# A two-layer transformer block on one core: the key layer's work moved two units ahead of the expert tiles, batches written out, another order of small loads, denominators one key tile later

## The edit

In `rope_attention` the denominators and their reciprocals stand one key tile later, and the product with them after the next pair's first key tile. In the last part the units keep their order, but each stands earlier: unit 15 is weighed at tile 14 instead of after the last tile, unit 0 of the batch after the next is multiplied after the last tile, and its predecessor's gathers move with it. The second half of the expert choice, which stood around the batch boundary, moves into the mask tiles and behind them. The statistics of the next batch are taken right after the last keys are added. The mask's first tiles are asked for before other loads, and they lie where the tile inputs lay instead of the tile outputs. The numbers of the 15 experts are read by one call instead of 15. All batches are written out; there is no loop.

```diff
-DEN_AT, K_AT, V_AT = 2, 6, (5, 7)
-RECIP_AT = (3, 4, 5, 6)
+DEN_AT, K_AT, V_AT = 3, 6, (5, 7)
+RECIP_AT = (4, 5, 6, 7)
...
-                        if kt == 7:
-                            normalise(b, t - 1)
+                    if t >= 2 and kt == 0:
+                        normalise(b, t - 2)
...
-UNIT_AT = {0: ("start", "start"), 1: ("normed", "normed"), 2: (("kt", 3), ("kt", 4)), 3: ("attended", "updated"),
-           4: ("summed", "normed2"), 5: ("routed", ("shared", 0)), 6: (("shared", 1), ("shared", 2)),
-           7: (("tile", 1), ("tile", 2)), 8: (("tile", 3), ("tile", 4)), 9: (("tile", 5), ("tile", 6)),
-           10: (("tile", 7), ("tile", 8)), 11: (("tile", 8), ("tile", 9)), 12: (("tile", 10), ("tile", 11)),
-           13: (("tile", 12), ("tile", 13)), 14: (("tile", 14), "end"), 15: ("end", "end")}
-CHOICE_AT = {("tile", 4): (0, 1, 2), ("tile", 6): (3, 4, 5), ("tile", 7): (6,), ("tile", 9): (7,)}
-LISTS_AT = {("shared", 2): (0, 0), ("shared", 3): (0, 1), ("tile", 0): (1, 0), ("tile", 2): (1, 1),
-            ("tile", 10): (2, 0), ("tile", 11): (2, 1), ("tile", 12): (3, 0), ("tile", 13): (3, 1)}
-KEYS_AT = {("shared", 3): 0, ("tile", 5): 1, ("tile", 11): 2, "end": 3}
-ACC_AT = {"context": 0, ("tile", 3): 1, ("tile", 10): 2, "end": 3}
+DOT_AT = {"normed": [(1, 1)], ("kt", 4): [(1, 2)], ("kt", 7): [(1, 3)], "normed2": [(1, 4)], "routed": [(1, 5)],
+          ("shared", 1): [(1, 6)], ("tile", 0): [(1, 7)], ("tile", 2): [(1, 8)], ("tile", 3): [(1, 9)],
+          ("tile", 5): [(1, 10)], ("tile", 7): [(1, 11)], ("tile", 8): [(1, 12)], ("tile", 10): [(1, 13)],
+          ("tile", 12): [(1, 14)], ("tile", 13): [(1, 15)], "end": [(2, 0)]}
+WEIGH_AT = {("kt", 0): (1, 1), ("kt", 6): (1, 2), "attended": (1, 3), "chosen": (1, 4), ("shared", 0): (1, 5),
+            ("shared", 2): (1, 6), ("tile", 1): (1, 7), ("tile", 3): (1, 8), ("tile", 4): (1, 9), ("tile", 6): (1, 10),
+            ("tile", 8): (1, 11), ("tile", 9): (1, 12), ("tile", 11): (1, 13), ("tile", 13): (1, 14),
+            ("tile", 14): (1, 15), "ended": (2, 0)}
+LATE_CHOICE_AT = {("kt", 1): (0,), ("kt", 2): (1,), ("kt", 3): (2,), "updated": (3, 4, 5, 6), "routed": (7,)}
+CHOICE_AT = {("tile", 4): (0, 1), ("tile", 5): (2,), ("tile", 6): (3, 4), ("tile", 7): (5,), ("tile", 9): (6,),
+             ("tile", 10): (7,)}
+SCORES_AT = {("shared", 0): (0, 0), ("shared", 1): (0, 1), ("shared", 2): (1, 0), ("shared", 3): (1, 1),
+             ("tile", 8): (2, 0), ("tile", 10): (2, 1), ("tile", 11): (3, 0), ("tile", 13): (3, 1)}
+LISTS_AT = {("shared", 1): (0, 0), ("shared", 2): (0, 1), ("shared", 3): (1, 0), ("tile", 0): (1, 1),
+            ("tile", 9): (2, 0), ("tile", 11): (2, 1), ("tile", 12): (3, 0), ("tile", 14): (3, 1)}
+ACC_AT = {"context": 0, ("tile", 1): 1, ("tile", 8): 2, ("tile", 15): 3}
+KEYS_AT = {"routed": 0, ("tile", 2): 1, ("tile", 9): 2, ("tile", 16): 3}
+KEYS_ADDED_AT = {("shared", 0): 0, ("tile", 3): 1, ("tile", 10): 2, "end": 3}
...
-        y = shared_c[:, 0:2 * DIM].rearrange("p (n s) -> p n s", n=2)
-        xs = shared_c[:, 2 * DIM:4 * DIM].rearrange("p (n s) -> p n s", n=2)
+        xs = shared_c[:, 0:2 * DIM].rearrange("p (n s) -> p n s", n=2)
+        y = shared_c[:, 2 * DIM:4 * DIM].rearrange("p (n s) -> p n s", n=2)
...
@@ sync engine, a batch
                 if keys:
-                    stop_until(sp, used, UNITS2 * b + 3 * KEY_HEADS)
-                    proj_tile(b + 1, 0)
-                    stop_until(sp, used, UNITS2 * b + 4 * KEY_HEADS)
+                    stop_until(sp, used, UNITS2 * (b + 1))
                     proj_tile(b + 1, 1)
-                if not first:
-                    wait_stored(sp, b)
                 for kt in range(KT):
                     if kt >= 2:
                         stop_until(sp, s_out, KT * b + kt - 1)
+                    elif b and kt == 0:
+                        stop_until(sp, xsT_made, TILES * b)
+                    elif b:
+                        wait_stored(sp, b)
                     sp.dma_start(mask[:, kt % 2, :], d["maskT"][kt * P:(kt + 1) * P, :]).then_inc(mask_in[kt % 2], 16)
-                    if kt == 4:
-                        if not first:
-                            stop_until(sp, moe_out, b)
-                            sp.dma_start(d["out"][b - 1], x_now[:]).then_inc(stored, 16)
-                        if keys:
-                            if first:
-                                stop_until(sp, misc_made, FIRST.made(0, ("v", KT // 2 - 1)))
-                            sp.dma_start(ctxT, d["ctxT"][b + 1]).then_inc(ctx_loaded, 16)
+                    if kt == KT - 2 and b:
+                        stop_until(sp, moe_out, b)
+                        sp.dma_start(d["out"][b - 1], x_now[:]).then_inc(stored, 16)
                 if keys:
+                    if b == 0:
+                        stop_until(sp, misc_made, FIRST.made(0, ("v", KT // 2 - 1)))
+                    sp.dma_start(ctxT, d["ctxT"][b + 1]).then_inc(ctx_loaded, 16)
...
 # gpsimd, a batch
-                if keys:
-                    for u in range(2):
-                        gather(b + 1, u)
                 norm.power(pool, 2 * b)
-                if not first:
+                gathers(b + 1, 2, 3)
+                if b:
                     results_back(b - 1)
-                if keys:
-                    for u in range(2, 5):
-                        gather(b + 1, u)
+                gathers(b + 1, 3, 6)
                 norm.power(pool, 2 * b + 1)
-                if keys:
-                    for u in range(5, 7):
-                        gather(b + 1, u)
+                gathers(b + 1, 6, 8)
                 scatter(b)
-                if keys:
-                    for u in range(7, UNITS2):
-                        gather(b + 1, u)
+                gathers(b + 1, 8, UNITS2)
+                gathers(b + 2, 0, 2)
...
 # vector engine, a batch
-                norm.statistics(dve, 2 * b, x_next)
-                if keys:
-                    for piece in range(2, 6):
-                        choose(b + 1, 1, piece)
-                point("start")
...
                 norm.apply(dve, 2 * b, x_next)
-                if keys:
-                    for piece in range(6, 8):
-                        choose(b + 1, 1, piece)
                 point("normed")
...
-                    if kt == 2 and not first:
+                    if kt == 5 and b:
                         add_results(b - 1)
...
                 route_choice(o, b)
                 if keys:
                     for n in range(2):
                         add_v_bias(o, b, n)
+                point("chosen")
                 route_places(o, b)
...
                 point("end")
                 if keys:
-                    if lists_too:
-                        for piece in range(2):
-                            choose(b + 2, 1, piece)
-                    add_keys(o, b, b + 1, XT - 1)
-                    stop_until(dve, misc_out[o.bank(("keys", XT - 1))], o.out(b, ("keys", XT - 1)))
+                    next_statistics(o, b)
+                point("ended")
+
+            def next_statistics(o, b):
+
+                stop_until(dve, misc_out[o.bank(("keys", XT - 1))], o.out(b, ("keys", XT - 1)))
+                norm.statistics(dve, 2 * (b + 1) if o is not FIRST else 0, x_next)
...
 # tensor engine, a batch
-                expert = [pe.value_load(expert_no[0:1, i:i + 1], min_val=0, max_val=MOE - 1) for i in range(TILES)]
+                _, expert = nc.values_load_multi_w_load_instructions(
+                    expert_no[0:1, 0:TILES], engines=[mybir.EngineType.PE], min_val=0, max_val=MOE - 1)
...
 # every engine
-            batch(0, True, True, first=True)
-            with pe.Fori(1, BATCH - 2) as b:
-                batch(b, True, True)
-            batch(BATCH - 2, True, False)
-            batch(BATCH - 1, False, False)
+            for b in range(BATCH):
+                batch(b)
```

More of the change, by code:

```diff
@@ L945 @@
-CHOICE_AT = {("tile", 4): (0, 1, 2), ("tile", 6): (3, 4, 5), ("tile", 7): (6,), ("tile", 9): (7,)}
-LISTS_AT = {("shared", 2): (0, 0), ("shared", 3): (0, 1), ("tile", 0): (1, 0), ("tile", 2): (1, 1),
-            ("tile", 10): (2, 0), ("tile", 11): (2, 1), ("tile", 12): (3, 0), ("tile", 13): (3, 1)}
-QUERIES_AT = {("tile", 6): 2, ("tile", 8): 3}
-KEYS_AT = {("shared", 3): 0, ("tile", 5): 1, ("tile", 11): 2, "end": 3}
-ACC_AT = {"context": 0, ("tile", 3): 1, ("tile", 10): 2, "end": 3}
+DOT_AT = {"normed": [(1, 1)], ("kt", 4): [(1, 2)], ("kt", 7): [(1, 3)], "normed2": [(1, 4)], "routed": [(1, 5)],
+          ("shared", 1): [(1, 6)], ("tile", 0): [(1, 7)], ("tile", 2): [(1, 8)], ("tile", 3): [(1, 9)],
+          ("tile", 5): [(1, 10)], ("tile", 7): [(1, 11)], ("tile", 8): [(1, 12)], ("tile", 10): [(1, 13)],
+          ("tile", 12): [(1, 14)], ("tile", 13): [(1, 15)], "end": [(2, 0)]}
@@ L953 @@
+QUERIES_AT = {"queried": (0, 1), ("tile", 6): (2,), ("tile", 8): (3,)}
+ACC_AT = {"context": 0, ("tile", 1): 1, ("tile", 8): 2, ("tile", 15): 3}
```

(154 more changed lines are left out.)

1 line of the change is left out of this document (removed).

## The computation

```python
# layer 0, attention (16 heads of 64, rotary keys)
attn = softmax(clip(einsum('bhnd,bhsd->bhns', q, k) * scale, -11.0, 11.0))
x = x + tanh(g_xattn[0]) * (einsum('bhns,bhsd->bhnd', attn, v) @ Wo + bo)
# layer 0, key layer (4 heads, 2 x 128 subkeys, TOP_K = 8); q is normalised over all batches
ts1, ti1 = top_k(s1, 16); ts2, ti2 = top_k(s2, 16)
fs, tci = top_k(ts1[..., :, None] + ts2[..., None, :], 8)
probs = softmax(fs); eidx = i1 * 128 + i2
hg = H_all[eidx]                                   # H_all = gelu(latents @ W1)
act = gelu(einsum('nhkf,nf->nhk', hg, x_proj)) * probs
x = x + tanh(g_ffn[0]) * (einsum('nhk,nhkf->nf', act, hg) @ Wv / 4)
# layer 1, attention without softmax, one head of 256
logits = relu(qp @ kp.T) / sqrt(256) + mask        # qp, kp, vp = relu(. @ W + bias)
x = x + tanh(g_xattn[1]) * relu(logits @ vp)
# layer 1, experts: a shared one and the best 2 of 8, gates by sigmoid
h = silu(xe @ w_in[e]) * (xe @ w_swiglu[e]); out[e] = h @ w_out[e]
x = x + tanh(g_ffn[1]) * (shared + sum(out))
```

## Baseline

| what | us |
|---|---|
| median of three runs (4270.25 to 4280.74) | 4280.53 |
| the profiled execution's own time | 4274.45 |
| its span | 4272.8 |
| TensorE busy in the span | 3496.0 |
| VectorE, GpSimd, ScalarE busy | 2593.4, 2428.3, 1439.7 |
| TensorE busy in the first 1900 us | 1778.06 |
| TensorE busy in 250 us, from 2900 to 3150 | 194.04 |
| first transposes of batch 0 and of batch 7 in the last part | 2333.96 and 4061.58, so 246.8 a batch |
| one expert tile's step on TensorE, from 2707 to 2753 (e.g. 2712.42 to 2718.86) | about 6.45 |
| one unit on VectorE: dot; weigh | 1.22 + 1.22; 0.17 + 1.23 + 0.69 + 0.42 + 0.29 |
| granted TensorE clock in the span | 0.913 |

### Profiler output for the unedited kernel

How to read it: one execution, slowest core, us unless ns; L and a number is a source line. 1 busy time by engine, 2 the same in 40 slices (tenths; PEclk the granted TensorE clock), 3 DMA queues, 4 the chain that set the end, 5 groups by cost and what they waited for, 6 DMA issues and landing times. The chain is left out here.

```text
span 4272.8 us, 44057 instructions
## 1 busy us (share of the span) xinstructions
PE 3496.0 (82%) x11808; PEld 1622.7 (38%) x11808; DVE 2593.4 (61%) x4568; ACT 1439.7 (34%) x2118; POOL 2428.3 (57%) x1758
## 2 busy tenths in 40 slices
PE   7999999999999999997632887868688686877877
PEld 2232232323232232323311544435355453544544
DVE  3857658484866858475576565665656556574521
ACT  3434434343434434342311242413324241332412
POOL 5647566564747566473267567566665655666410
PEclk9999999999999999998765898989889798888989
DMA  2011010101001010002486434344343444334311
GB/s 97 20 29 25 15 40 15 40 20 31 23 12 40 15 40 20 20 20 76 109 170 88 74 77 90 67 89 66 72 86 76 85 69 88 68 70 87 66 46 46
DMA packets 140441, 244.74 MB, mean 57 GB/s; under 512 B 32208, under 2 KB 88720, under 8 KB 137872
## 3 DMA queue, kind: packets, MB, share of 16 engines
q0 software_dynamic: 41216, 96.54, 15.6%
q1 hardware_dynamic: 98880, 145.78, 11.5%
q10 hardware_dynamic: 144, 0.00, 0.0%
HBM read 165.79 MB, written 42.86 MB: 49 GB/s over the span
## 5 line engine op out<-in xcount | busy, mean ns | idle before, releaser
L1305 POOL DMA_INDIRECT s_rows<-hidden_table,s_expert_at x1024 | 1053.9, 1029 | 625.4 <-issue 363.1
L496 DVE TENSOR_SCALAR s_probs<-ps_scores 128x1024 f32<-128x1024 f32 x512 | 619.3, 1213 | 446.2 <-PE ps_scores L615 399.3
L375 ACT ACTIVATE s_probs<-s_probs 128x1024 f32<-128x1024 f32 x512 | 541.3, 1057 | 907.1 <-DVE s_probs L496 905.9
L615 PE MATMUL ps_scores<-s_query,s_krope 64*128 64x512 f32 x2048 | 582.0, 646 | 23.9 <-DVE s_probs L496 14.6
L629 PE MATMUL ps_av<-s_probs,s_v 128*64 128x512 f32 x2048 | 549.7, 617 | 0.5 <-ACT s_probs L375 0.5
L280 POOL TENSOR_TENSOR s_pool_prob_sum<-s_pool_prob_sum,s_probs 128x1024 f32<-128x1024 f32 x192 | 452.9, 2359 | 78.4 <-ACT s_probs L375 64.9
L259 POOL TENSOR_TENSOR s_krope<-s_kraw,s_cosT 128x1024 f32<-128x1024 f32 x64 | 154.8, 2419 | 441.1 <-ACT s_kraw L354 441.1
L1766 DVE TENSOR_TENSOR s_logits<-s_logits,s_ps_b 128x512 f32<-128x512 f32 x152 | 104.5, 688 | 393.3 <-PE s_ps_b L1989 189.5
L615 PEld LDWEIGHTS ps_scores<-s_query,s_krope 64*128 64x128 f32 x2048 | 156.3, 186 | 441.4 <-issue 299.4
L1989 PE MATMUL s_ps_a<-s_w_in,s_ctxT_or_tiles 128*128 x480 | 243.0, 631 | 64.5 <-issue 39.2
L478 DVE RECIPROCAL s_recip<-s_recip 128x128 f32<-128x128 f32 x256 | 237.9, 937 | 78.0 <-ACT s_recip L352 78.0
(11 more groups left out here) (204 smaller groups left out, 5177.4 us busy)
## 6 DMA issues: line engine op xcount, KB each, us to landing
s_kswap<-s_kraw SPq DMA_DIRECT2D x256, 128.0 KB, 2.3
s_rows<-hidden_table,s_expert_at POOLq DMA_INDIRECT x1024, 3.6
s_mask_or_rows<-in_maskT SPq DMA_DIRECT2D x64, 256.0 KB, 3.9
s_mask_or_rows<-expert_slots SPq DMA_DIRECT2D x120, 128.0 KB
expert_results<-s_mask_or_rows SPq DMA_DIRECT2D x120, 128.0 KB
s_context<-in_ctx POOLq DMA_DIRECT2D x8, 1024.0 KB, 5.4
s_ctxT_or_tiles<-in_ctxT SPq DMA_DIRECT2D x8, 1024.0 KB, 7.9
s_x_in<-in_x POOLq DMA_DIRECT2D x8, 512.0 KB, 3.8
```

What stands on the lines that cost most here:

```text
L375: nc.scalar.activation(p, p, ACT.Exp, scale=SCALE).then_inc(exp_done, 1)
L496: nc.vector.tensor_scalar(probs[:, i % PROB_SLOTS, :], ps_s[i % SCORE_SLOTS][:], CLIP / SCALE, -CLIP / SCALE, ALU.min, ALU.max).then_inc(c ...
L615: ins = nc.tensor.matmul(ps_s[i % SCORE_SLOTS][:, a * SEQ:(a + 1) * SEQ], krope[head, t % K_SLOTS, kt * P:(kt + 1) * P], query[head, t % 2 ...
L1305: nc.gpsimd.indirect_dma_start(out=rows[:, slot, k, :], out_offset=None, in_=d["table"], in_offset=bass.IndirectOffsetOnAxis(ap=expert_at[ ...
```

## Timing with the edit

Change in run time: -1.6%.

The changed kernel takes 4210.64 us (4202.98 to 4212.31), the kernel before 4279.44 us in the same rounds: a ratio of 0.9839, 95% interval 0.9827 to 0.9852. It is faster by about 69 us, not by the 180 us forecast, and lies above the stated range.

A forecast was written before the change was run, and what follows sets the result against it. TensorE was taken to set the first stage's pace and to idle about 60 of 247 us per last-stage batch. Terms -40 - 142 - 28 - 32 + 45, about -195, shaded for new waits, gave 4100 us, between 4040 and 4185.

The forecast's parts named there:

- The denominators: First stage, attention: TensorE's 53.1 us wait for the probability sum mostly goes, some given back for reciprocals sharing a key tile; -40 us.
- The hole between batches: Last stage, last expert product to next transposes: GpSimd's gathers and norm power come last; -22 us in six batches, -142 in all.
- The charge against it: Last stage: rows scattered later, VectorE with some 6 us of work in nearly every 6.45 us tile; +5 to 6 us a batch, +45.
- The strongest rival in the forecast: Expert tiles: fuller VectorE and GpSimd set the pace, 8.9 us instead of 6.45, adding about 257 us; about 4335 us; slower: 0.04.
- The masks: Last stage, mask tiles: mask loads first in the queue save perhaps 4 us a batch, less a later context load; -28 us.
- The expert numbers and the shared sum: Last stage, before the first expert tile: of a 5.55 us wait, 4 us taken off eight times; -32 us.

## Looking back

### Why the prediction was wrong

The main cause of the measured outcome: between the last expert product of a batch and the first transposes of the next, TensorE was all but idle for some 30 us, called the hole below. The change took 126.9 us out of the seven holes, and 93.7 us came back inside the expert tiles (the 15 steps of 128 expert rows in a batch). They came back because TensorE's own order now holds three small products of the key layer at the very tile at which VectorE does the work that they need, or still reads the memory bank that they write to. With nothing but these products (and a fourth that follows the first of them) asked for one to three tiles later, the kernel took 4135.04 us instead of 4210.64, and the tiles of seven batches took 783.1 us instead of 860.7. That is 77.6 of the 93.7 us. The kernel with them moved lies inside the range that was forecast for the change.

**The denominators (the sums of probabilities in the first stage, made one key tile later), forecast at -40 us: right in kind, too large.** TensorE's wait for the probability sum fell from 53.1 to 0.4 us, but that of the scores for the clipping rose from 13.3 to 33.7 us, probably because a reciprocal now shares a key tile with an addition on VectorE. With this part alone put back the kernel took 28.7 us more.

**The hole between batches, forecast at -142 us: right in kind, 15 us too large.** It was said that eight gathers of 1.25 us and the norm's power would end it, about 12 us after the last expert product starts. It is 13.5 us in the batch shown, and over seven batches the hole fell from 203.0 to 76.0 us. The turn of the loop was part of that hole, but is not a gain by itself: with only the loops written out the hole fell by 18.3 us, and the kernel before took 4272.84 us beside 4277.15, as the earlier start came back as a wait for the masks. Which of the moved pieces closed the rest of the hole was not separated.

**The charge against it, +5 to 6 us a batch (45 us in all), is the step that failed.** It took the price to be VectorE's load, some 6 us of work in nearly every tile of 6.45, and a later scattering of rows. The load was not the price: VectorE is busy for 75.08 us of a batch's tiles, 5.0 us a tile, whether these take 124 us or 113. What was left out is where TensorE asks for the result. Before, unit 7 was weighed at tile 2 and the sum of units 4 to 7 asked for at tile 3; after, both stand at tile 1. TensorE reaches it at 2664.6, the weighing ends at 2670.7, and the products of tile 2 stand behind it. The same holds at tile 8 for unit 11, and at tile 9 the keys of those units wait 4.12 us for a bank that VectorE is still searching for the best subkeys. The waits of 6.27 and 4.12 us are also followed by a stretch with a granted clock of about 0.6 of full, in which four products take 2.71 or 3.27 us instead of 1.88. So the charge was 13.4 us a batch (93.7 over seven).

The Trainium skill, "PSUM — Partial Sum Buffer", section "Engine vs sequencer instructions", says that products "start and complete in program order" on TensorE. The trace agrees: with only the first sum asked for a tile later, the products of tile 2 start 13.5 us after those of tile 0 (2664.11 and 2650.63); in the changed kernel they stand behind the sum and start after 18.4 us (2672.66 and 2654.27). That kernel took 4176.05 us.

The strongest rival in the forecast had the tiles grow as well, to 8.9 us each and 4335 us in all (its own terms, -197 and +257 on 4280, give 4340), because VectorE and GpSimd would be too full. The tiles did grow, to 8.2 us on the mean, but not for that reason: with the work of both engines left where it was (but for two small additions on VectorE) and TensorE's requests later, they took 7.5.

**The masks, forecast at -28 us: queries and mask tiles took 4.3 us more in all.** VectorE's waits for masks fell from 78.4 to 27.6 us between 2400 and 4200:

```profile
DVE s_logits L1800 <- DMA s_mask_or_rows<-in_maskT: 27.6, 7, 4.6
```

But TensorE's waits for the logits behind them fell only from 26.5 to 20.2 us in seven batches. The last mask tile is now asked for at 2575.11, right behind the store of the last batch's output at 2574.66, and its logits start at 2582.36; TensorE waits 3.25 us for them (SPq below is the queue of SyncE, which asks for the transfers).

```profile
2574.66 0.35 SPq L1253 DMA_DIRECT2D out<-s_x_now  x1
2575.11 0.37 SPq L1250 DMA_DIRECT2D s_mask_or_rows<-in_maskT  x1
...
2582.36 0.69 DVE L1800 SCALAR_TENSOR_TENSOR s_logits<-s_ps_a,s_mask_or_rows 128x512 f32<-128x512 f32 x1 [4.02 <-DMA s_mask_or_rows<-in_maskT]
```

And TensorE's wait for the second norm, which ends this stretch, rose from 17.8 to 30.1 us in seven batches; unit 3's weighing has come before the update of the rows that this norm needs, which is the likely reason. The order of the queue may still have been needed: with only the loops written out, and the old queue, holes shorter by 18.3 us in sum gave 17.6 us back in this stretch.

**The expert numbers and the shared sum, forecast at -32 us: +2.8 us with the routing.** TensorE's wait before the first tile fell from 47.9 to 31.9 us over the eight batches, half of the forecast (5.55 to 3.86 us in the batch shown). What is left of it is probably the read of the numbers: the shared sum, for which TensorE also waits there, is finished at 2651.05, the tile starts only at 2654.27, and the profile names nothing else. The gain was spent in the same stretch. Unit 4's weighing and the rest of the choice stand there in return. There is also a wait of the kind that failed in the tiles: the keys of units 0 to 3, now asked for right behind the routing, wait for a bank that VectorE still reads, 17.3 us in seven batches. No run moved that product. In the last batch, which has no key work, this stretch fell from 43.9 to 39.9 us, the 4 us of the forecast.

The sum of what was measured: about -27 in the first stage by the traces, -3.5 until the first batch, -126.9 + 93.7 + 4.3 + 2.8 over seven batches, -5 in the last: -62 us in the two profiled executions, and 69 by the medians. Against the forecast the tiles are the largest miss, some 49 us; the masks and the expert numbers together, two gains that did not come, are about 63 more.

### What to carry to other kernels

When work of one engine is moved earlier, look at the place in every other engine's order at which its result is asked for; a product that is asked for in the tile in which it becomes ready stops all products behind it, even if both engines have time to spare. So count, beside the load of each engine in a tile, the distance between the end of the work and the request, and leave at least one step between them (here one tile for the sums and three for the keys were enough). An earlier start is a gain only as far as the next inputs (here the masks) arrive earlier too.

### What was not expected of the hardware

A pause of TensorE of 6.27 us, or of 4.12 us, cost more than itself: the granted clock of the 4 to 4.5 us behind it was 0.58 and 0.62, though in the second case it had still been 1.00 during the pause. The cost is small beside the pauses: over the tiles of one batch TensorE was busy for 104.14 us with them and for 102.41 us with the products moved. The wait of 2.67 us at tile 8 shows no slow product behind it: the four that follow it take 1.88 us. But with only the first sum moved, a wait of 2.96 us is followed by two groups of four that take 2.83 and 2.77 us.
